# Moving two units of an index-ordered scatter from the last relational stage to the dense-mean stage

## The diff under test

`dense_mean` gets units 0 to 7 of the scatter instead of 0 to 5, the first relational block units 8 to 12 instead of 6 to 10 (still five), the second units 13 to 16 instead of 11 to 16 (four instead of six). Nothing else is different.

```diff
         dense_mean(m, nc, counts, relation_weights(0),
-                   lambda pool: scatter_a.run(pool, m.posA, m.rec_inA, 0, 6))
+                   lambda pool: scatter_a.run(pool, m.posA, m.rec_inA, 0, 8))
...
             def sort_a(pool):
-                scatter_a.run(pool, m.posA, m.rec_inA, 6, 11)
+                scatter_a.run(pool, m.posA, m.rec_inA, 8, 13)
             def rest_of_sort_a(pool):
-                scatter_a.run(pool, m.posA, m.rec_inA, 11)
+                scatter_a.run(pool, m.posA, m.rec_inA, 13)
                 scatter_a.load(pool, m.ra)
```

## What the kernel has to compute

```python
def _L1_gnn_ref(feature, src, dst, W, b):               # "second layer": dense mean
    neigh = segment_sum(feature[src], dst, n)
    hk_neigh = neigh / jnp.maximum(degs, 1.0)[:, None]
    return relu(jnp.concatenate([feature, hk_neigh], -1) @ W + b)

def _rel_graph_conv(h, src, dst, etypes, norm, basis, comp, bias, loop_w, apply_relu):   # third layer, run twice
    hb = jnp.einsum('nd,bdo->bno', h, basis)             # 4 bases
    coef = comp[etypes]                                  # 8 relations
    m = sum(coef[:, b, None] * hb[b][src] for b in range(4)) * norm[:, None]
    return segment_sum(m, dst, n) + bias + h @ loop_w

def _L3_gnn_ref(x, edge_indices, edge_types, W, ...):    # fourth layer: attention for each of 4 relations
    ...                                                  # needs the edges ordered by (node tile, relation)
```

## Baseline

| | |
|---|---|
| time, median of 3 runs | 2844.06 us (2837.74 to 2846.02) |
| the profiled execution | time 2842.78 us, span 2841.1 us |
| PE, DVE, ACT, POOL busy | 80%, 73%, 51%, 51% of the span |
| scatter into `recA` | 170 DMAs, 424.5 us of POOL, 2497 ns mean |
| blocks, by their first instructions | scatter begins 954.69; first relational 1078.96; its gather 1279.85; second relational 1522.08; its gather 1749.47 |
| granted clock, 1060 to 1078 and 1078 to 1100 | 1.00 and 0.69 |
| granted clock, 1690 to 1749 and 1749 to 1760 | 0.51 and 0.50 |

### Its profile

The page is one execution under the profiler, slowest core; times in us unless marked ns, Lnnn a source line. Parts: engine busy times, 40 slices in busy tenths (PEclk is TensorE's granted clock), DMA queues, the critical chain, the costliest instruction groups (busy, mean ns, idle before and its releaser), DMA issues. The chain is left out here.

```text
span 2841.1 us, 33104 instructions
## 1 busy us (share of the span) xinstructions
PE 2267.1 (80%) x7361; PEld 1102.2 (39%) x7362; DVE 2062.0 (73%) x4037; ACT 1462.1 (51%) x3780; POOL 1448.0 (51%) x1265
## 2 busy tenths in 40 slices
PE   1987657899996997868988962997499955699988
PEld 1744434444442443323333431332333324344445
DVE  6898878176766716985776991655599978799876
ACT  0038862188883003436653532664366635688854
POOL 0000000077772476987777996775277720477700
PEclk9989988999998998989999995999599985799999
DMA  2000040300003022338784344776112132477710
GB/s 105 19 1 1 1 159 0 104 3 3 3 3 137 12 52 59 126 119 275 207 263 103 120 149 149 216 211 164 8 43 46 46 93 83 147 206 205 199 46 26
DMA packets 128567, 278.03 MB, mean 98 GB/s; under 512 B 33762, under 2 KB 36599, under 8 KB 128443
## 3 DMA queue, kind: packets, MB, share of 16 engines
q0 software_dynamic: 62480, 150.74, 20.4%
q1 hardware_dynamic: 65962, 125.83, 12.5%
HBM read 208.77 MB, written 67.34 MB: 97 GB/s over the span
## 5 line engine op out<-in xcount | busy, mean ns | idle before, releaser
L157 POOL DMA_INDIRECT recA<-rec_blk,pos_blk x170 | 424.5, 2497 | 72.6 <-issue 41.2
L1641 PE MATMUL ps<-rows,stage 128*128 128x512 f32 x704 | 350.2, 622 | 139.4 <-DMA rows<-rel_table,ix_src 128.7
L1574 POOL DMA_INDIRECT rows<-rel_table,ix_src x352 | 344.5, 979 | 121.7 <-issue 57.9
L1623 DVE TENSOR_TENSOR region<-region,ps 128x512 f32 x352 | 241.8, 687 | 136.0 <-PE ps L1641 108.2
L1477 POOL DMA_INDIRECT rows<-xt_table,ib x208 | 202.7, 974 | 206.7 <-ACT ib L1445 142.5
L152 POOL COPY pos_blk<-posC 125x5 uint32 (+1 forms) x34 | 12.9, 379 | 554.6 <-POOLq L876 554.4
L2101 PE MATMUL ps<-region,own 128*128 128x512 f32 x640 | 287.6, 609 | 0.0
L1966 PE MATMUL ps<-region,rows 128*128 128x512 f32 x640 | 276.3, 592 | 0.0
L1641 PEld LDWEIGHTS ps<-rows,stage 128*128 128x128 f32 x704 | 121.2, 192 | 365.2 <-issue 238.2
L157 POOL DMA_INDIRECT recC<-rec_blk,pos_blk x170 | 224.5, 1320 | 72.6 <-issue 42.5
L1350 DVE TENSOR_REDUCE rows<-ps 128x8 f32<-128x1024 f32 x208 | 242.1, 1219 | 23.3 <-PE ps L1403 19.7
(11 more groups left out here) (365 smaller groups left out, 4283.5 us busy)
## 6 DMA issues: line engine op xcount, KB each, us to landing
rel_table<-region SPq DMA_DIRECT2D x20, 1024.0 KB, 4.3
rel_table<-rows SPq DMA_DIRECT2D x20, 1024.0 KB, 4.3
xt_table<-stage SPq DMA_DIRECT2D x40, 256.0 KB, 2.1
region<-xt_table SPq DMA_DIRECT2D x10, 1024.0 KB, 14.0
region<-in_w SPq DMA_DIRECT2D x9, 1024.0 KB, 22.1
region<-in_spline_wT SPq DMA_DIRECT2D x8, 1024.0 KB, 5.4
region<-in_basis SPq DMA_DIRECT2D x8, 1024.0 KB, 8.8
count_table<-region SPq DMA_DIRECT2D x10, 640.0 KB, 2.9
```

The source lines that it names most:

```text
L157: pool.indirect_dma_start(out=self.table, out_offset=bass.IndirectOffsetOnAxis(ap=m.pos_blk[:, u, j:j + 1], axis=0), in_=m.rec_blk[:, u, j ...
L1574: pool.indirect_dma_start(out=m.rows[:, c % G, :], out_offset=None, in_=table, in_offset=bass.IndirectOffsetOnAxis(ap=index[:, c:c + 1], a ...
L1623: v.tensor_tensor(acc, acc, m.ps[:, 2 * s, :], op=ALU.add).then_inc(added, 1)
L1641: pe.matmul(m.ps[:, 2 * s, :], onehot[:, c % HOT, :], m.rows[:, g, :], start=True, stop=True).then_inc(summed, 1)
```

## Forecast, written ahead of the run

Each block was taken to close with its slowest engine: VectorE in dense mean, GpSimd in the second relational block. The terms -33.8 + 23.3 + 1 = -9.5 us gave 2834.5 us, range 2829 to 2842.

## Measured

About level: a run takes 0.37% less time than it did.

| | before | changed |
|---|---|---|
| time, median of the runs | 2841.07 us | 2832.86 us |
| the profiled execution's time | 2842.78 us | 2825.28 us |
| its span | 2841.1 us | 2823.6 us |

The ratio is 0.9963 with a 95% interval of 0.9949 to 0.9976: 10.5 us faster (6.8 to 14.5), 2841.07 times 0.0037. Single runs of the same kernel lie up to 20 us apart, and the traced execution of the changed kernel is one of its faster ones. So the two traces differ by 17.5 us, and the medians by less. One of the 14 runs of the changed kernel took 3182.43 us at a granted clock of 0.72, where all others had 0.91 to 0.92; the ratio leaves it out.

What follows compares the result with a forecast made beforehand.

Steps and rivals of the forecast that it cites:

- dense mean grows by 23.3 us: End of dense mean: four added halves take 33.8 us, 10.5 us hide in GpSimd's slack, so the block costs 23.3 us more.
- all 33.8 us come off the second relational block: End of the second relational block: its last four halves, 8.4 us each, all run behind VectorE's work; removing them saves 33.8 us.
- GpSimd still closes that block: End of the second relational block: with eight halves GpSimd ends its scatter at about 1705.6 us, near the last store's landing.
- the first relational block runs as before, only shifted: First relational block: it keeps five units, TensorE doesn't bound it, so its length should stay the same apart from 1 us.
- 1 us is lost to the clock: Start of the first relational block: TensorE sits idle 23 us longer ahead of it, for which 1 us was added.
- the strongest way to the other side: Close of the first relational block: one more stretched scatter of 12.3 us cancels the gain, giving 2847 us; slower had chance 0.06.

## Afterwards

### Why the prediction was right on the whole, and where it was off

The forecast was 2834.5 us, 9.5 us faster; the kernel came to 2832.86, 10.5 us faster by the ratio. The main cause is as forecast: the work left a block where it stood at the end and went to one where part of it hid behind VectorE. That the median came so close to the sum is partly luck, for the first pair of traces differs by 17.5 us, and a second pair of traces and runs on another chip showed no gain. Five engines meet at the end of each block. Dense mean ends with VectorE, and GpSimd had about 10 us to spare there (its idle time before the next block went from 13.65 us to 3.54), so that two units of scatter (20 indirect DMAs), 33.8 us of GpSimd's time, lengthened that block by only 23.5 us. The second relational block ends with GpSimd, and without the two units it took 189.6 us instead of 226.7.

That it is this slack was shown by moving the units elsewhere. With the two units put into the first relational block, that block ended with GpSimd, 35 us behind VectorE, and took 228.5 us instead of 200.2; the kernel was no faster (ratio 1.0012, 0.9992 to 1.0033). Whether that block has slack isn't fixed: in five traces in which everything up to its end was as in the kernel before, its last scatter ended 3 to 11 us behind VectorE's last addition in three, and 27 and 45 us ahead of it in two. With three units moved into dense mean, that block took 234.8 us, the second relational block stopped at 182.2 us, where its own last store closes it, and the kernel was slower (1.0022). With one unit moved it was 7.6 us faster (0.9973).

- Forecast: dense mean grows by 23.3 us. It was 23.5 us in the first pair of traces, 24.6 in the second. The term was right.
- Forecast: all 33.8 us come off the second relational block. This is the term that was sized as fixed, and it isn't. It was 37.1 us in the first pair of traces and 25.7 us in a second pair on another chip, where the kernel before took 208.1 us for that block and the changed one 182.4. There the two kernels were equally fast (ratio 1.0004, 0.9993 to 1.0016). The first pair of traces (-17.5 us) flatters the change; the medians on that chip give -10.5.
- Forecast: with eight halves left (a half is half a unit, five scatters, 8.4 us when nothing holds them), GpSimd still closes that block. So it was in the first pair, where the last scatter ended 3.7 us behind the issue of the last store. In the second pair the scatter was done 57 us ahead of it, the last store closed the block, and what GpSimd saved beyond that was worth nothing.
- The reason why the saving isn't fixed is the scatters that run beside VectorE. Scatters and VectorE's additions in the second relational block of the kernel before, each view by itself:

```profile
1544.00 12.29 POOL L157 DMA_INDIRECT recA<-rec_blk,pos_blk  x1 [0.30 <-issue]
...
1576.26 12.28 POOL L157 DMA_INDIRECT recA<-rec_blk,pos_blk  x1 [0.30 <-issue]
...
1592.45 12.27 POOL L157 DMA_INDIRECT recA<-rec_blk,pos_blk  x1 [0.30 <-issue]
```

```profile
1539.23 15.99 DVE L2035 SCALAR_TENSOR_TENSOR region<-region,comp 128x512 f32<-128x512 f32 x24 [18.27 <-ACT region L2078]
1555.32 15.99 DVE L2035 SCALAR_TENSOR_TENSOR rows<-region,comp,rows 128x512 f32<-128x512 f32 x24
1571.50 15.99 DVE L2035 SCALAR_TENSOR_TENSOR region<-region,comp 128x512 f32<-128x512 f32 x24 [0.19 <-ACT region L2078]
1587.61 16.06 DVE L2035 SCALAR_TENSOR_TENSOR rows<-region,comp,rows 128x512 f32<-128x512 f32 x24
```

  A scatter takes 1.2 us alone. The three ended at 1556.3, 1588.5 and 1604.7, each about 1 us after the end of a streak of 24 additions (1555.2, 1587.5, 1603.7). By how the scatters meet the streaks, a half takes 16, 19 to 21 or 29 to 32 us there. Four halves are left behind VectorE in this trace and two in the kernel's trace on the other chip; each costs 8.4 us. When VectorE's additions took one of their two inputs from PSUM instead of SBUF (stale values, and one PSUM bank less for TensorE), with the same lengths and the same DMA traffic, no scatter was held, the block took 182.7 us and the kernel 37 us less (25 to 49). When the block's stores were left out instead, nine scatters were held as before, and it took 223.2 us. The Trainium skill, "SBUF — State Buffer", section "Who interferes with whom", says that a VectorE instruction with two SBUF inputs contends with a GpSimd instruction that reads SBUF, and one with a single SBUF input outside the two-port modes doesn't; the traces agree, with nine held scatters and none.
- Forecast: the first relational block runs as before, only shifted, and 1 us is lost to the clock. It was 3.2 us shorter in the first pair and 2.7 in the second, and the 1 us did not show: this term had the wrong sign. The first matmuls of that block took 12.4 us instead of 14.0 (27 of them) although TensorE had been idle 35 instead of 11 us: the granted clock was 0.73 over the block's first 22 us, against 0.69. In four other traces, of kernels in which nothing up to the end of that block was changed, it took 193.5 to 202.9 us, so 3 us lie within what the same code shows.
- Forecast: the strongest way to the other side is one more held scatter at the close of the first relational block, 2847 us. The held scatters were the right risk in the wrong block. They take the gain away where fewer of them are long in the second relational block of the kernel before (208.1 us), and then the result is no change, not 2847 us.

Open: why the held scatters of the kernel before are shorter on the chip of the second pair (93 us in nine of them in that block, against 118 us in the first trace), and whether that changes with the chip or from run to run, was not tried. Nor was the changed kernel timed on the chip on which the runs with one unit, with three units and with the two units in the first relational block were taken.

### What to carry to other kernels

Work moved between barrier-closed blocks is worth what leaves the end of the one, less what sticks out of the other: read the idle time of the engine at the end of the receiving block before moving, and move no more than fits. Where the moved work runs at times beside another engine that holds it up, neither the tail nor the slack is a constant: take them from two traces before counting on a tenth of a per cent. The larger find lay beside the change: ending the contention was worth 37 us, where shifting its remains was worth 10 or nothing. Those 37 us are from a kernel that reads stale values; what it costs to have the right ones in PSUM was not measured.

### What the runs showed of the hardware

An indirect DMA issued by GpSimd (1.2 us alone) can be held while VectorE runs additions with both inputs in SBUF back to back, and then it isn't let through between two of them. In the second relational blocks of the nine traces with such additions there, every held scatter (one that took over 5 us) ended 1.05 to 1.07 us after the end of a streak of 24 additions; pauses of VectorE of 0.06 to 0.2 us were enough. The two last streaks followed each other without a pause, and there a scatter was held for up to 28.2 us. Not every scatter in a streak is held: several of each half pass in 1.2 to 1.7 us. Reading one input from PSUM made VectorE's additions no slower (743 ns in the mean against 745) and held none of 60 scatters. Two traces of one program, on two chips, differed by 18.6 us in that block, with TensorE, VectorE and ScalarE equally busy in both (145.9 and 145.4 us, 160.0 and 159.9, 80.8 and 80.7): the difference is how many scatters were left when VectorE ended.
